# Gated attention: the second half's output product moved into the score and mixing banks, the next norm's statistics and root moved ahead of the gated sums

**Profiler page.** The page is one execution under the profiler, slowest core; times in us unless marked ns, Lnnn a source line. Parts: engine busy times, 40 slices in busy tenths (PEclk is TensorE's granted clock), DMA queues, the critical chain, the costliest instruction groups (busy, mean ns, idle before and its releaser), DMA issues.

```text
span 3213.2 us, 54871 instructions
## 1 busy us (share of the span) xinstructions
PE 3066.5 (95%) x18392; PEld 2539.7 (79%) x18392; DVE 2252.7 (70%) x4871; ACT 1301.5 (41%) x1844; POOL 836.0 (26%) x822
## 2 busy tenths in 40 slices
PE   6998988999999999998899999999999999999997
PEld 5777766787787787787588888888888888889896
DVE  6687647777677677768666666666666666667887
ACT  2444424332232232226344444444444444444564
POOL 1111110000000000013034344434434434445444
PEclk9999998999999999999899999999999999999998
DMA  3001005433233233245200000000000000011110
GB/s 126 20 25 35 26 24 155 120 96 95 83 96 95 84 97 95 84 122 170 78 18 20 20 15 20 20 16 18 20 18 16 20 20 15 20 36 60 35 58 27
DMA packets 144846, 178.05 MB, mean 55 GB/s; under 512 B 33110, under 2 KB 87354, under 8 KB 144700
## 3 DMA queue, kind: packets, MB, share of 16 engines
q1 hardware_dynamic: 143980, 175.77, 18.2%
q10 hardware_dynamic: 720, 0.40, 0.1%
HBM read 145.54 MB, written 30.54 MB: 55 GB/s over the span
## 4 chain that ended last, share of the span: by engine, by line
PE 43%; DVE 5%; issue 1%; ACT 1%; POOL 1%; DVEq 0%; ACTq 0%; POOLq 0%
PE at_out L2479 27%; PE at_score L2506 7%; PE at_max L2496 6%; DVE at_half_max L2841 3%; ACT pi_staging L2680 1%; DVE at_bias_scratch L2997 1%; POOL pi_x L2335 0%; POOL ai_values L2339 0%; PE at_score L127 0%; PE at_score L128 0%; PE at_score L129 0%; DVE tl_a_rows_lo L2906 0%; PE at_max L2521 0%; PE at_score L2387 0%; PE at_max L127 0%
## 5 line engine op out<-in xcount | busy, mean ns | idle before, releaser
L2479 PEld LDWEIGHTS at_out<-ai_values,at_prob 128*128 128x128 f32 x8192 | 998.1, 191 | 74.9 <-issue 1.8
L2479 PE MATMUL at_out<-ai_values,at_prob 128*128 (+1 forms) x8192 | 1013.2, 275 | 0.0
L2841 DVE TENSOR_REDUCE at_half_max<-at_max 128x1 f32<-128x512 f32 x1024 | 659.2, 686 | 393.1 <-PE at_max L2496 387.2
L2622 ACT ACTIVATE at_prob<-at_score 128x1024 f32<-128x1024 f32 x512 | 524.2, 1024 | 691.9 <-PE at_score L2506 691.8
L1245 ACT ACTIVATE moe_hidden<-moe_hidden,moe_b 128x512 f32<-128x512 f32 x320 | 220.2, 690 | 648.2 <-PE moe_hidden L129 557.5
L2496 PE MATMUL at_max<-ai_k_stacks,ai_q_stacks 96*128 96x512 bf16 x1024 | 324.7, 386 | 11.6 <-DVE at_half_max L2841 3.3
L2289 POOL TENSOR_TENSOR at_product<-at_mixed,at_weight 128x1024 f32<-128x1024 f32 x64 | 123.5, 1930 | 709.9 <-DVE at_weight L2833 709.9
L2506 PE MATMUL at_score<-ai_q_stacks,ai_k_stacks 120*128 120x512 bf16 x1024 | 307.3, 381 | 0.4 <-ACT at_prob L2622 0.4
L1457 DVE TENSOR_TENSOR moe_hidden<-moe_hidden,moe_spread 128x512 f32<-128x512 f32 x256 | 176.7, 690 | 138.2 <-ACT moe_hidden L1245 126.6
L127 PE MATMUL moe_hidden<-moe_x_t_hi,moe_w_hi 128*128 128x512 f32 x640 | 256.9, 401 | 11.6 <-ACT moe_hidden L1245 6.4
L127 PE MATMUL moe_y<-moe_scaled_hi,moe_w_hi 128*128 128x512 f32 x640 | 255.0, 398 | 4.4 <-DVE moe_scaled_lo L1463 4.4
(11 more groups left out here) (510 smaller groups left out, 5005.8 us busy)
## 6 DMA issues: line engine op xcount, KB each, us to landing
moe_spread<-expert_weights_dram SPq DMA_DIRECT2D x512, 128.0 KB, 2.9
parts_dram<-pj_parts SPq DMA_DIRECT2D x16, 768.0 KB, 3.7
ai_q_stacks<-parts_dram SPq DMA_DIRECT2D x384, 32.0 KB, 1.7
ai_k_stacks<-parts_dram SPq DMA_DIRECT2D x384, 32.0 KB, 1.7
pi_x<-x_ga_dram SPq DMA_DIRECT2D x16, 512.0 KB, 4.1
pi_staging<-in_moe_w_dram SPq DMA_DIRECT2D x16, 512.0 KB, 4.5
gw_x_ln<-in_x_dram SPq DMA_DIRECT2D x4, 1024.0 KB, 6.7
ga_x_res<-in_x_dram SPq DMA_DIRECT2D x4, 1024.0 KB, 5.4
```

Of the source, the lines that this page charges most:

```text
L2479: mm = pe.matmul(mix_bank[:, place:place + V_USED], prob[head.half][:, j, t * P:(t + 1) * P], values[:, b * TILES + j, 0:V_USED], start=(j ...
L2622: act.activation(prob[scoring.half][:, t], score_ps[t % 2][:], ACT.Exp).then_inc(prob_ready, 1)
L2841: vec.tensor_reduce(half_max[:, t, half:half + 1], max_ps[half][:], X_AXIS, ALU.max).then_inc(max_read, 1)
```

**Starting point.**

| | before |
|---|---|
| median of 3 runs | 3214.36 us (3210.94 to 3215.91) |
| profiled execution, own time | 3215.12 us |
| its span | 3213.2 us |
| mean granted TensorE clock | 0.982 |
| TensorE busy over the span | 3066.5 us (95%) |
| VectorE busy | 2252.7 us (70%) |
| ScalarE busy | 1301.5 us (41%) |
| GpSimd busy | 836.0 us (26%) |
| from 60 to 560 us, TensorE waiting in shared banks for the value bias (L836) | 15.5 us in 4 waits, longest 5.4 |
| there, waiting for the query-key activation (L673) | 8.2 us in 3 waits, longest 2.9 |
| GpSimd's gate multiply (L534) and residual add (L537), mean of one | 0.80 and 0.78 us |

**Computes.**

```python
h = layernorm(x) * (1 + ca) + sa
# gated attention of h
xn  = layernorm(h) * ln_scale + ln_bias
hid = silu(xn @ W_hidden + b_hidden)
v, gate = hid[..., :512], hid[..., 512:]
qk  = silu(xn @ W_qk + b_qk)                       # width 128
q, k = qk * os_weight[0] + os_bias[0], qk * os_weight[1] + os_bias[1]
attn = square(relu(q @ k.T / n))
out  = (attn @ v) * gate
x = x + ga * (out @ W_out + b_out)
# then: mixture of experts, a second attention, and a channel-mix block
```

**Change tried.** The second half's output product gets four banks of its own, one for each of its four tiles of 128 tokens: the two score banks and the first two mixing banks, free between the last mixing step and the next trip's first scores. Its loops are turned: the blocks of the hidden width are outside, the tiles inside. The waits for these banks move to the next scores and the next mixing step. In the middle trips, VectorE does the next norm's statistics and variance ahead of the bias of these tiles, and GpSimd the root ahead of its gating. The first trip keeps its order of these pieces, and the last has none.

```diff
--- before.py
+++ after.py
@@ -448,6 +448,7 @@
         shared_ps = [room.ps(f"shared{n}", [P, 512]) for n in range(2)]
         score_ps = [room.ps(f"score{n}", [P, CHUNK]) for n in range(2)]
         o_ps = [room.ps(f"o{n}", [P, CHUNK]) for n in range(HT)]
+        y1_ps = [bank[:, 0:DIM] for bank in (score_ps[0], score_ps[1], o_ps[0], o_ps[1])]
 
         x_ln_in, x_ln_used, x_res_in, x_stored = sem("x_ln_in"), sem("x_ln_used"), sem("x_res_in"), sem("x_stored")
         var_ready, rstd_ready, rows_ready = sem("var_ready"), sem("rstd_ready"), sem("rows_ready")
@@ -486,7 +487,6 @@
                 pe.wait_ge(xt_ready, at(trip, CHUNKS * KT, u - T0 + 1))
             elif u < G0:
                 pe.wait_ge(qk_ready, at(trip, CHUNKS, u - QK0 + 1))
-                pe.wait_ge(y_biased[1], at(trip, CT, 0))
             elif u < V0:
                 pe.wait_ge(gate_ready, at(trip, CHUNKS * HT, u - G0 + 1))
             elif u < Y0:
@@ -539,13 +539,15 @@
 
                 def trip_of(trip, first, last):
                     if not first:
+                        if not last:
+                            rsqrt(trip + 1, 1)
                         gate_and_add(trip - 1, 1)
                     pool.wait_ge(x_ready, at(trip, TILES, 0))
                     pool.tensor_tensor(mark[:], power[:, 0:1], power[:, 0:1], ALU.mult).then_inc(marked, 1)
                     pool.tensor_copy(gate_now[:], mod[:, trip, GATE_A]).then_inc(gate_copied, 1)
                     pool.wait_ge(gate_copied, at(trip, 1, 1))
                     pool.wait_ge(marked, at(trip, 1, 1))
-                    if not last:
+                    if first:
                         rsqrt(trip + 1, 1)
                     pool.wait_ge(x_res_in, at(trip, 16, 16))
                     if not last:
@@ -557,24 +559,29 @@
             @block.tensor
             def _(pe):
                 start_counters(pe, shared_full, y_full1, score_full, o_step)
-                def project(batch, c, trip):
+                def project(trip):
 
                     for t in range(CT):
-                        if c == 0:
-                            shared_free(pe, trip, Y0 + t)
-                        elif t >= 2:
-                            pe.wait_ge(y_biased[1], at(batch, CT, t - 1))
-                        elif trip is None:
-                            pe.wait_ge(y_biased[0], at(batch, CT, CT))
-                        else:
-                            pe.wait_ge(qk_ready, at(trip, CHUNKS, t + 1))
+                        shared_free(pe, trip, Y0 + t)
                         for m in range(HT):
                             if t == 0:
-                                pe.wait_ge(og_ready, at(batch, CHUNKS * HT, HT * c + m + 1))
+                                pe.wait_ge(og_ready, at(trip, CHUNKS * HT, m + 1))
                             mm = product3(pe, shared_ps[t % 2][:, 0:DIM],
                                           cut(og, slice(None), m, slice(t * P, (t + 1) * P)),
                                           cut(w_out, slice(None), m), m == 0, m == HT - 1)
-                        mm.then_inc(y_full1 if c else shared_full, 1)
+                        mm.then_inc(shared_full, 1)
+
+                def project_second(batch):
+
+                    pe.wait_ge(relu_ready, at(batch, STEPS, STEPS))
+                    pe.wait_ge(og_scaled, at(batch, CHUNKS * HT, HT + 2))
+                    for m in range(HT):
+                        pe.wait_ge(og_ready, at(batch, CHUNKS * HT, HT + m + 1))
+                        for t in range(CT):
+                            mm = product3(pe, y1_ps[t], cut(og, slice(None), m, slice(t * P, (t + 1) * P)),
+                                          cut(w_out, slice(None), m), m == 0, m == HT - 1)
+                            if m == HT - 1:
+                                mm.then_inc(y_full1, 1)
 
                 def turn_rows(trip, u):
 
@@ -602,7 +609,7 @@
                                           k == 0, k == KT - 1)
                         mm.then_inc(shared_full, 1)
                     if not first:
-                        project(trip - 1, 1, trip)
+                        project_second(trip - 1)
                     for m in range(HT):
                         for c in range(CHUNKS):
                             use = G0 + m * CHUNKS + c
@@ -617,6 +624,8 @@
                     def scores(s):
                         c, j = divmod(s, TILES)
                         pe.wait_ge(qk_split, at(trip, CHUNKS, max(c, j // CT) + 1))
+                        if s < 2:
+                            pe.wait_ge(y_biased[1], at(trip, CT, 0))
                         pe.wait_ge(relu_ready, at(trip, STEPS, max(0, s - 1)))
                         product3(pe, score_ps[s % 2][:], cut(k_t, slice(None), slice(j * P, (j + 1) * P)),
                                  cut(q_t, slice(None), slice(c * CHUNK, (c + 1) * CHUNK)),
@@ -641,15 +650,17 @@
                         pe.wait_ge(attn_ready, at(trip, STEPS, s + 1))
                         pe.wait_ge(v_ready, at(trip, TILES, j + 1))
                         for m in range(HT):
+                            if s == 0 and m < 2:
+                                pe.wait_ge(y_biased[1], at(trip, CT, 0))
                             if j == 0 and c > 0:
                                 pe.wait_ge(og_scaled, at(trip, CHUNKS * HT, HT * (c - 1) + m + 1))
                             mm = product3(pe, o_ps[m][:], cut(v, slice(None), j, slice(m * P, (m + 1) * P)),
                                           cut(attn, slice(None), s % RING), j == 0, j == TILES - 1)
                             mm.then_inc(o_step, 1)
                         if s == TILES + 1:
-                            project(trip, 0, trip)
+                            project(trip)
                 trips(pe, trip_of)
-                project(BATCH - 1, 1, None)
+                project_second(BATCH - 1)
 
             @block.scalar
             def _(act):
@@ -776,7 +787,7 @@
                         else:
                             vec.wait_ge(shared_full, at(batch, USES, Y0 + t + 1))
                         vec.wait_ge(x_ready, at(batch, TILES, max(0, n - 1)))
-                        vec.tensor_tensor(y_tmp[:, n % 2], shared_ps[t % 2][:, 0:DIM], out_bias[:],
+                        vec.tensor_tensor(y_tmp[:, n % 2], y1_ps[t] if c else shared_ps[t % 2][:, 0:DIM], out_bias[:],
                                           ALU.add).then_inc(y_biased[c], 1)
 
                 def turned_low(trip, u):
@@ -791,7 +802,10 @@
                     if first:
                         for u in range(CHUNKS * KT):
                             turned_low(trip, u)
+                    pieces = [] if last else normalise(trip + 1)
                     if not first:
+                        for piece in pieces[:2]:
+                            piece()
                         bias_y(trip - 1, 1)
                     for c in range(CHUNKS):
                         part = (slice(None), slice(c * CHUNK, (c + 1) * CHUNK))
@@ -818,8 +832,7 @@
                         vec.tensor_tensor(attn[1][:, s % RING], square[:], attn[0][:, s % RING].bitcast(F32),
                                           ALU.subtract).then_inc(attn_ready, 1)
 
-                    pieces = [] if last else normalise(trip + 1)
-                    for piece in pieces[:EARLY_PIECES]:
+                    for piece in pieces[0 if first else 2:EARLY_PIECES]:
                         piece()
                     del pieces[:EARLY_PIECES]
                     squares(0)
```

**Predicted.** At the gated attention's batch boundaries TensorE and VectorE were taken to bound the time in turn. The terms -4.2 - 4.2 - 5.3 + 0.9 sum to -12.8 us, giving 3202 us, range 3195 to 3209.

**Effect.** Change in run time: -0.39%.

| | before | after |
|---|---|---|
| median, six runs each | 3211.9 us (3208.6 to 3215.9) | 3199.4 us (3197.6 to 3201.4) |
| ratio of the runs | | 0.9961, 95% interval 0.9949 to 0.9973 |
| profiled execution, own time | 3215.12 us | 3198.6 us |
| its span | 3213.2 us | 3196.7 us |
| mean granted TensorE clock | 0.982 | 0.985 |

The kernel is 12.5 us faster, 0.39%. The busy times are the same on three engines; TensorE's is 12 us lower with the same 18392 matmuls; 7.5 of these lie between the second batch's start and the first matmul of the experts, where fewer matmuls run at the lower clock. The wait for the value bias has become longer, not shorter. One run of all, of the kernel told last among the experiments, took 9049.2 us at a granted clock of 1.0, which no trace explains, and the ratios leave it out.

The account below looks back on a forecast made before the run.

Parts of the forecast that it names:

- VectorE's chain up to the first value bias: At the two batch boundaries with statistics: first value bias 4.2 us earlier, taken as the gain at each.
- the fourth tile's output bias, delayed by the root on GpSimd: At boundaries with statistics: gating starts behind the root, so this bias ends near 162.3 rather than 161.2, 1.1 us later.
- From there to the first value bias: VectorE at boundaries with statistics: moving statistics and root ahead removes the 5.36 us from 168.43 to 173.79.
- TensorE's part: At batch boundaries: gates start 5.3 us earlier; counts in full only ahead of the last batch, elsewhere TensorE stalls longer.
- The price at the end of the stage: End of the stage: first tile complete only with the fourth block, GpSimd's four tiles follow one by one; plus 0.9 us.
- The way to a slower kernel: Output product: bank changes slow all 192 matmuls to 0.21 us, 17 us more, near 3220 us; chance of slower 0.03.

Follow-up runs that it names:

- the kernel told last among the experiments: The kernel after, with the output product's two loops exchanged again (tiles outside) in the same four banks: median 3201.6 us, ratio 0.9959.

**Why the prediction was right.**

The forecast was 3202 us, 12.8 us less than the kernel then measured; measured were 3199.4 us, 12.5 us less than the kernel before in the same comparison.

The main cause is VectorE's order: the next norm's statistics and root moved into a gap in which VectorE had been idle, ahead of the output bias. At the two boundaries with statistics, the forecast said, VectorE's chain up to the first value bias ends last, and the new order brings it 4.2 us forward. The trace has 4.3 us at each: from a batch's first query-key matmul to the point where TensorE goes on with the value projection behind its stall took 34.52 us before and 30.22 after, and at the next boundary 34.38 and 30.12. Of the 14.3 us that the trace gained from the second batch to the experts' first matmul, 9.5 lie in the second and the third batch, 5.2 in the fourth, and 0.4 were lost again at the end. With VectorE's and GpSimd's part alone the kernel took 3202.3 us against 3213.9, 11.7 us less; with the product's part alone, 3204.5 us, 9.4 us less.

The 4.2 us came out right by two errors that cancel. Counted from the query-key start, the fourth tile's output bias, delayed by the root on GpSimd, came 0.7 us later (0.67 and 0.74), where 1.1 was forecast. From there to the first value bias the way became 5.0 us shorter, where 5.4 was forecast: the six query-key scalings, casts and subtractions of each half lie on this way, and beside the delayed gating all twelve took 7.68 us instead of 7.28. By itself the new order brought the value projection 3.7 us forward; the other 0.6 need the earlier product too, without which VectorE waited 0.51 us for the first activated scores at each of the two boundaries.

TensorE's part was said to bring the gate projection 5.3 us forward and to count only ahead of the last batch, since elsewhere it lengthens the stall. Both held: the gate projection started 5.4 us sooner behind the query-key start, the stall grew from 5.41 to 6.58 us, and the fourth batch, where VectorE has no statistics to do, became 5.2 us shorter. Of the 5.4 us, 3.0 lie ahead of the output product, which no longer waits for the activation, and 2.4 in the product: it and the short wait for the bias behind it took 8.13 us before, in part at the lower clock and 0.21 us per matmul, and 5.75 after. Turning the product's loops back in the same banks delayed the gate projection by 3.6 us at the first boundary and did not move the value projection there.

The price at the end of the stage was mis-sized: forecast 0.9 us, measured 0.4 up to the experts' first matmul. The order did cost nearly what was forecast: the first bias came 0.77 us later behind the start of the last product (5.04 for 4.27), and GpSimd's last add 0.7 us later (11.53 for 10.83). Part of it was hidden by a load: the experts' first steps wait for their modulation as well, which is loaded at the same distance behind that add, and it landed after 4.5 us instead of 5.0.

The way to a slower kernel, a price for changing the bank with every three matmuls, did not come about: one matmul per 0.12 us, in one bank or across four. Its figure was not added up rightly either: 17 us more than the forecast and 5.3 us of TensorE's gain lost give 3224 us, not 3220.

What the forecast left out is the clock behind the stall. Before, the stall of 5.41 us was followed by matmuls at the lower level, 1.2 GHz, one per 0.43 us, and a granted clock of 0.66 over 8 us. After the change the stall is longer and the clock falls again (0.77). With VectorE's and GpSimd's part alone the stall is 1.04 us, the clock stays at 1.00, and the batch behind it takes 71.43 us instead of 73.05 after the change. This is one reason why the parts do not add up, 11.7 and 9.4 us alone and 12.5 together; the other is that both shorten the way to the same value bias, by 3.7 and 1.7 us alone and 4.3 together. In the traces the two reasons come to 2.6 and 2.1 us over the second and the third batch, of the 8.6 us that are missing in the measured times; the rest is within the intervals of the ratios, some 4 us to either side. In these two batches, each counted to the next query-key start, VectorE's part alone wins 11.1 us in the trace and the whole change 9.5: there the earlier product brings the value projection 0.6 us forward and loses 1.2 to 1.6 us behind it, with the long stall and the low clock. By these single traces it earns its place only ahead of the last batch. On the paces at both levels: the Trainium skill, "TensorE: Matmul & The Clock Gate", section "Wait — 56ns, not 53.3ns?", has 427 ns from start to start for 512 columns at 1.2 GHz and 216 ns at 2.4 GHz. The trace agrees at the lower level (0.43 us) and is a little above it at the upper (0.23 us, with a weight load for every matmul).

How much of the clock's return differs from one execution to another stays open. From the value projection behind a fall to the next query-key start took 72.7 to 74.1 us in these traces, each of one execution, and 73.89 and 72.75 us behind two stalls of the same 5.41 us in the kernel before, so terms of a microsecond there are not settled by them.

**What to carry to other kernels.**

Ask for each boundary which engine ends last there, and count a lead of another engine as zero until the wait that it meets is gone. Work that an engine does while others wait for it belongs into its own idle gap further ahead, even at the price of a small delay behind it. A stall that is shortened to about a microsecond can win twice, since TensorE may then keep its upper clock: it did behind 1.04 us here, and did not behind 3.00 us or more. Letting the waiting engine arrive sooner at the same stall can give that back.

**What the runs showed of the hardware.**

GpSimd's gating slows VectorE's query-key work where the two meet. The timeline of the kernel after, VectorE:

```profile
163.53 0.96 DVE L819 CAST ga_q_t_hi<-ga_q_tmp 128x512 fp32r<-128x512 f32 x1
...
167.80 0.42 DVE L819 CAST ga_q_t_hi<-ga_q_tmp 128x512 fp32r<-128x512 f32 x1
```

The same cast takes 0.96 us while GpSimd multiplies and adds (to 165.1), and 0.42 us behind that. In the kernel with the product alone GpSimd's last add ends at 162.1, and the last slow cast begins at 161.44. The Trainium skill, "SBUF — State Buffer", section "Who interferes with whom", says that a VectorE cast in its two-port mode and a GpSimd instruction lock each other out of a shared pair of ports. The trace agrees with that, 0.96 us against 0.42. So delaying the gating behind the root moves this collision too: with the change three of VectorE's scalings and casts at the boundary take about 0.96 us, before it two did.

Four accumulation groups open in four banks at a time cost nothing to alternate between: 48 matmuls of 256 columns from 150.45 to 156.20 in the kernel after, 0.12 us each, the pace of the kernel before within one bank.
